# Decoder layer on one core: the second part with a new order of its products, banks shared anew, one set of operations for the three norms, and the second norm on ScalarE

### What does this kernel compute?

```python
x = layernorm(x + attention(x))                       # first part; its norm is norm 1
# cross attention: D = 64 rows are projected, 8 heads of 64 columns
q, k, v = Wq @ x + bq, Wk @ ctx + bk, Wv @ ctx + bv   # per sequence, (64, 512)
p = softmax(q_h @ k_h.T / sqrt(64))                   # per head, 64 x 64
x = layernorm(x + Wo @ concat(p @ v_h) + bo)          # norm 2
# routed layer of 8 experts
routing = softmax(x @ gate_w.T)                       # (tokens, 8)
out = (x * (routing @ in_scale)) @ sign(weight).T * (routing @ out_scale) + bias
x = layernorm(x + out)                                # norm 3
```

### What does the change do?

Five things change, all in the second part. TensorE's list gets a new order, and which products share a bank is dealt anew, with the waits that this needs. Norm 2 is applied by ScalarE as a scale and an offset, in place of VectorE's subtract and multiply. GpSimd makes the scales and offsets of norm 1 of tile s + 2, norm 2 of tile s - 3 and norm 3 of tile s - 6 in one set of four operations on up to three columns, at the head of a step. The statistics of norm 1 and its application are made two tiles further ahead. The lists of VectorE and ScalarE are put in a new order to match; the router's maximum and exponential move into the step of the logits.

```diff
-BANK_V, BANK_K, BANK_Q, BANK_XS, BANK_Y, BANK_CROSS = 0, 2, 4, 4, 6, 6
-BANK_ROUTE, BANK_X2, BANK_SIGN, BANK_IN, BANK_LOGIT, BANK_OUT = 0, 0, 1, 2, 3, 6
+BANK_V, BANK_K, BANK_Q, BANK_CROSS, BANK_XS, BANK_Y = 0, 2, 4, 4, 6, 6
+BANK_X2, BANK_LOGIT, BANK_SIGN, BANK_IN, BANK_ROUTE, BANK_OUT = 0, 0, 1, 2, 3, 3
...
-        norm_const = sb(two, "norm_const", [P, 3])
+        norm_const = sb(two, "norm_const", [P, 3, 3])
...
+        def power_call(k, t):
+            return t + (0, 5, 8)[k]
...
            def project_v(t):
+                if t >= 4:
+                    pe.wait_ge(r_exp_done, t - 3)
...
            def project_k(t):
+                    pe.wait_ge(out_scale_copied, t - 4)
-                if t >= 4:
-                    pe.wait_ge(r_exp_done, t - 3)
...
            def project_q(t):
-                    pe.wait_ge(x_shifted, t)
+                    pe.wait_ge(q_copied, t)
+                if t >= 3:
+                    pe.wait_ge(sum2_done, t - 2)
...
            def score_x(t):
+                if t == 0:
+                    pe.wait_ge(resid_added, 4 * ALL)
+                else:
+                    pe.wait_ge(x_shifted, t)
+                if t >= 2:
+                    pe.wait_ge(y_copied, t - 1)
...
            def weigh(t):
                 pe.wait_ge(x_normed, t + 1)
-                if t == 0:
-                    pe.wait_ge(resid_added, 4 * ALL)
-                else:
-                    pe.wait_ge(sum2_done, t)
+                pe.wait_ge(x_shifted, min(t + 2, TILES))
+                if t >= 1:
+                    pe.wait_ge(y_copied, t)
...
            def cross(t):
-                if t >= 2:
-                    pe.wait_ge(out_scale_copied, t - 1)
+                if live(t + 2):
+                    pe.wait_ge(q_copied, t + 3)
+                if t >= 1:
+                    pe.wait_ge(sum2_done, t)
...
            def turn_x2(t):
-                    pe.wait_ge(routing_copied, t)
+                    pe.wait_ge(r_exp_done, t)
...
            def logits(t):
-                if live(t + 3):
-                    pe.wait_ge(k_copied, t + 4)
-                else:
-                    pe.wait_ge(r_exp_done, t)
...
             def route(t):
                 pe.wait_ge(routed, t + 1)
                 if live(t + 4):
-                    pe.wait_ge(xv_copied, t + 5)
+                    pe.wait_ge(k_copied, t + 5)
+                if t >= 1:
+                    pe.wait_ge(out_scale_copied, t)
...
            def scale_in(t):
-                elif t >= 1:
+                if t >= 1:
                     pe.wait_ge(u_done, t)
...
             def scale_out(t):
-                if live(t + 2):
-                    pe.wait_ge(y_copied, t + 3)
-                else:
-                    pe.wait_ge(sum2_done, TILES)
-                    pe.wait_ge(out_scale_copied, t)
+                pe.wait_ge(routing_copied, t + 1)
...
             over_groups(pe, iteration, finish)
...
                     project_v(s)
                 if live(s):
                     project_k(s)
-                if live(s - 4):
-                    route(s - 4)
-                if live(s - 2):
-                    weigh(s - 2)
-                if live(s):
                     project_q(s)
                 if live(s - 5):
                     sign_product(s - 5)
                 if live(s - 3):
                     turn_x2(s - 3)
+                if live(s - 2):
+                    weigh(s - 2)
+                if live(s - 4):
+                    route(s - 4)
+                if live(s - 3):
+                    logits(s - 3)
                 if live(s - 4):
                     scale_in(s - 4)
                     scale_out(s - 4)
-                if live(s - 3):
-                    logits(s - 3)
                 if live(s):
                     score_x(s)
                 if live(s - 2):
...
             def apply_first(t):
-                act.wait_ge(offset_done[0], t + 1)
+                act.wait_ge(offset_done, power_call(0, t) + 1)
                 apply_norm(0, resid[:, t, :], resid[:, t, :], x1_done)
...
+            def apply_second(t):
+                if t >= 2:
+                    act.wait_ge(x2_turned, t - 1)
+                    act.wait_ge(x2_biased_done, t - 1)
+                act.wait_ge(offset_done, power_call(1, t) + 1)
+                apply_norm(1, x2[:, t % 2, :], xsum2[:, :], x2_done)
...
             def finish(n):
+                apply_first(2)
...
             over_groups(act, iteration, finish)
 
             for s in range(1, STEPS):
-                if live(s - 4):
-                    route_exponential(s - 4)
                 if live(s) and s > 1:
                     copy_v(s)
+                if live(s - 3):
+                    apply_second(s - 3)
                 if live(s - 1):
                     x_exponential(s - 1)
-                if live(s) and s > 1:
-                    apply_first(s)
+                if live(s - 3):
+                    copy_x2(s - 3)
+                if live(s - 2):
+                    copy_y(s - 2)
                 if live(s - 4):
                     copy_route(s - 4)
                 if live(s - 6):
                     apply_last(s - 6)
-                if live(s - 2):
-                    copy_y(s - 2)
                 if live(s - 3):
-                    copy_x2(s - 3)
+                    route_exponential(s - 3)
                 if live(s - 4):
                     copy_out_scale(s - 4)
                     split_u(s - 4)
+                if live(s + 2):
+                    apply_first(s + 2)
...
             def stats_landed(k, t):
                 dve.wait_ge(norm_step[k], 2 * t + 1)
-                if not isinstance(t, int) or t >= 1:
-                    dve.wait_ge(rstd_done[k], t)
-                    if k != 1:
-                        dve.wait_ge(offset_done[k], t)
+                if t >= 1:
+                    dve.wait_ge(var_done, 2 * power_call(k, t - 1) + 2)
...
-            def apply_second(t):
-                if t >= 2:
-                    dve.wait_ge(x2_turned, t - 1)
-                    dve.wait_ge(x2_biased_done, t - 1)
-                dve.wait_ge(rstd_done[1], t + 1)
-                v.tensor_scalar(x2[:, t % 2, :], xsum2[:, :], moments[:, 1, 0:1], rstd[:, 1:2],
-                                ALU.subtract, ALU.mult).then_inc(x2_done, 1)
...
                 sign_tile(1)
+                first_stats(2)
...
             over_groups(dve, iteration, finish)
+            first_stats(3)
             for s in range(1, STEPS):
-                if live(s - 4):
-                    route_max(s - 4)
+                if live(s - 3):
+                    add_cross(s - 3)
+                    dve.wait_ge(sum2_done, s - 2)
+                    stats_of(1, s - 3, xsum2[:, :])
+                if live(s - 3):
+                    stats_landed(1, s - 3)
+                    moments_of(1)
                 if live(s - 1):
                     x_shift(s - 1)
                 if live(s - 4):
                     route_rows(s - 4)
-                if live(s - 3):
-                    add_cross(s - 3)
-                    dve.wait_ge(sum2_done, s - 2)
-                    stats_of(1, s - 3, xsum2[:, :])
                 if live(s):
                     copy_k(s)
-                if live(s - 3):
-                    stats_landed(1, s - 3)
-                    moments_of(1)
+                    copy_q(s)
                 if live(s - 1):
                     x_sums(s - 1)
-                if live(s - 3):
-                    apply_second(s - 3)
-                if live(s):
-                    copy_q(s)
                 if live(s - 5):
                     scale_signed(s - 5)
-                if live(s + 1):
-                    first_stats(s + 1)
+                if live(s - 3):
+                    route_max(s - 3)
+                if live(s + 3):
+                    first_stats(s + 3)
                 if live(s - 4):
                     scale_u(s - 4)
                 if live(s - 5):
                     last_stats(s - 5)
...
-                gp.memset(norm_const[:, k:k + 1], value).then_inc(constants_set, 1)
+                gp.memset(norm_const[:, k, :], value).then_inc(constants_set, 1)
...
-            def power(k, t, used):
...
+            def power(call, first, second, last):
+                tiles = [(k, t) for k, t in enumerate((first, second, last)) if t is not None]
+                cols = slice(tiles[0][0], tiles[-1][0] + 1)
+                if first is not None:
+                    pool.wait_ge(norm_step[0], 2 * first + 2)
+                    if first >= 1:
+                        pool.wait_ge(x1_done, first)
+                if second is not None:
+                    pool.wait_ge(norm_step[1], 2 * second + 2)
+                    if second >= 1:
+                        pool.wait_ge(x2_done, second)
+                if last is not None:
+                    pool.wait_ge(norm_step[2], 2 * last + 2)
+                    if last >= 1:
```

(87 more changed lines are left out.)

### Where does the old version spend its time?

The page is one execution under the profiler, slowest core; times in us unless marked ns, Lnnn a source line. Parts: engine busy times, 40 slices in busy tenths (PEclk is TensorE's granted clock), DMA queues, the critical chain, the costliest instruction groups (busy, mean ns, idle before and its releaser), DMA issues.

```text
span 1332.5 us, 25962 instructions
## 1 busy us (share of the span) xinstructions
PE 1224.7 (92%) x9952; PEld 1015.2 (76%) x9952; DVE 830.7 (62%) x1413; ACT 568.1 (43%) x994; POOL 638.2 (48%) x610
## 2 busy tenths in 40 slices
PE   7799999999999999999999999999999998788875
PEld 6688788878887888778887788788878887666664
DVE  6567655665556555645564656555665556789983
ACT  4344334434444444444444444334434445245552
POOL 5533644354435353635354533544354433367774
PEclk9899999999999999999999999999999999989996
DMA  6100110000100010001000100010000002001110
GB/s 218 50 1 1 37 48 1 1 33 1 48 1 33 1 48 1 32 1 48 0 1 33 48 1 1 33 48 1 0 32 1 0 1 68 26 27 65 51 40 34
DMA packets 12879, 37.26 MB, mean 28 GB/s; under 512 B 2736, under 2 KB 3376, under 8 KB 10848
## 3 DMA queue, kind: packets, MB, share of 16 engines
q1 hardware_dynamic: 12768, 35.61, 7.7%
HBM read 31.41 MB, written 4.19 MB: 27 GB/s over the span
## 4 chain that ended last, share of the span: by engine, by line
PE 62%; DVE 20%; issue 8%; ACT 6%; POOL 3%; DMA 0%; DVEq 0%; SPq 0%; ACTq 0%; POOLq 0%
PE ps L332 13%; PE ps L331 13%; PE ps L333 13%; PE ps L365 5%; ACT v_high L636 5%; PE ps L367 5%; PE ps L366 5%; DVE prob L885 3%; DVE row_max L891 3%; PE ps L355 2%; PE ps L356 2%; PE ps L342 2%; DVE v_low L826 2%; DVE prob L895 2%; DVE o_low L826 2%
## 5 line engine op out<-in xcount | busy, mean ns | idle before, releaser
L1197 POOL TENSOR_TENSOR swapped<-swapped,const 128x512 f32<-128x512 f32 x160 | 207.2, 1295 | 433.8 <-ACT swapped L636 431.2
L636 ACT ACTIVATE swapped<-ps 64x512 f32<-64x512 f32 x320 | 189.9, 593 | 436.4 <-PE ps L333 396.8
L331 PE MATMUL ps<-x_high,w_high 128*128 128x512 f32 x768 | 302.7, 394 | 5.6 <-DVE by_cos L875 4.1
L332 PE MATMUL ps<-x_low,w_high 128*128 128x512 f32 x768 | 299.6, 390 | 2.5 <-issue 2.3
L333 PE MATMUL ps<-x_high,w_low 128*128 128x512 f32 x768 | 299.9, 390 | 0.0
L875 DVE TENSOR_TENSOR by_cos<-ps,const 128x512 f32<-128x512 f32 x160 | 110.6, 692 | 271.3 <-ACT swapped L636 204.5
L365 PE MATMUL ps<-wo_high,o_high 128*128 128x512 f32 x512 | 210.8, 412 | 40.4 <-DVE o_low L826 40.4
L367 PE MATMUL ps<-wo_high,o_low 128*128 128x512 f32 x512 | 203.6, 398 | 0.0
L366 PE MATMUL ps<-wo_low,o_high 128*128 128x512 f32 x512 | 203.5, 397 | 0.0
L1205 POOL TENSOR_TENSOR q_rot<-by_cos,swapped 128x512 f32<-128x512 f32 x128 | 167.0, 1305 | 13.5 <-DVE by_cos L875 4.1
L331 PEld LDWEIGHTS ps<-x_high,w_high 128*128 128x128 f32 x768 | 144.7, 188 | 35.7 <-DVE by_cos L875 4.8
(11 more groups left out here) (106 smaller groups left out, 1786.1 us busy)
## 6 DMA issues: line engine op xcount, KB each, us to landing
stage<-in_wqkv SPq DMA_DIRECT2D x7, 1536.0 KB, 6.8
stage<-in_wo SPq DMA_DIRECT2D x8, 1024.0 KB, 4.9
resid<-in_x SPq DMA_DIRECT2D x4, 1024.0 KB, 12.6
ctx_t<-in_ctx SPq DMA_DIRECT2D x16, 256.0 KB, 3.0
out<-final SPq DMA_DIRECT2D x16, 256.0 KB, 2.4
stage<-in_wqkv SPq DMA_DIRECT2D x1, 1280.0 KB, 8.5
raw_w<-in_f_w SPq DMA_DIRECT2D x1, 1024.0 KB
stage<-in_wqkv SPq DMA_DIRECT2D x1, 256.0 KB, 3.4
```

The lines of the kernel that those rows point to most:

```text
L331: mm(acc, w_high[:, k, cols], x_high[:, k, tok], start=(k == 0), stop=False)
L332: mm(acc, w_high[:, k, cols], x_low[:, k, tok], start=False, stop=False)
L636: return nc.scalar.activation(dst, src, ACT.Copy)
L1197: gp.tensor_tensor(part, part, sin.unsqueeze(1).to_broadcast([P, 8, T]), ALU.mult)\
```

### What were the times without the change?

| | before |
|---|---|
| median of 3 executions | 1337.56 us (1335.4 to 1338.81) |
| profiled execution's own time | 1334.24 us |
| its span in the trace | 1332.5 us, 25962 instructions |
| busy, share of the span | PE 92%, VectorE (DVE) 62%, GpSimd (POOL) 48%, ScalarE (ACT) 43% |
| softmax of the second part, from 1100 us on: exponential on ACT, mean of one | 628 ns |
| sum on DVE behind it, mean of one | 658 ns |
| its reciprocal on DVE, mean of one | 204 ns |
| u_low on POOL, mean of one | 1271 ns |
| xsum on POOL, mean of one | 1268 ns |

### Did it help?

New time over old: 1.0129, so slower.

The changed kernel is slower: 1355.72 us median (1347.54 to 1358.69, 4 executions) against 1337.17 us before, ratio 1.0129 with a 95% interval of 1.0083 to 1.0176, so 18.5 us more by the medians. The profiled execution took 1358.69 us with a span of 1356.8 us; its span is 24.3 us above the one before, so differences read from these two traces come out higher than the 18.5 us of the medians.

What follows compares the result with a forecast made beforehand. VectorE bounds the 9.79 us step, then a GpSimd loop at 9.0 to 9.1: 7 to 8 us less over ten steps, filling and drain 1 to 3 less, start about 1 back; about 9 in all, 1328.5 us (1320 to 1336).

Steps and rivals of the forecast that it cites:

- the loop that was to hold the step at 9.0 to 9.1 us: Repeating steps: GpSimd's norm through ScalarE, VectorE and back to GpSimd, about 8.5 us, near 9.0 with some nine hand-overs.
- VectorE set the pace before: Repeating steps of the second part: VectorE busy 19.01 us in 20, about 9.3 us of each 9.79 us step.
- an operation of 1.09 us: Repeating steps: the second norm leaves VectorE's list, with the small wait for its scale.
- The prediction's 8.5 us: Repeating steps: the work claimed to be left for VectorE per step once the second norm is gone.
- the split of u: Repeating steps: one of three GpSimd additions, each nearly 1.28 us, counted before GpSimd reaches the next norm.
- the 7.2 that the prediction had for it: Repeating steps: GpSimd's norm around to its last addition, part of the about 8.5 us loop before hand-overs.
- the power in its loop: Repeating steps: GpSimd's power for scale and offset, 0.56 us, within about 1.3 us with three small operations.
- Filling and drain: Filling and draining steps: GpSimd's two saved powers and the earlier router exponential gain 1 to 3 us.
- the longer start: Start of the second part: the early statistics give about 1 us back.
- The rival named in the prediction: Repeating steps: TensorE waits for second norm's transpose, step 9.8 us or more, 1341 us; slower by over 0.3% given 0.08.

### Why was the prediction wrong?

The prediction was 1328.5 us, faster by 9; measured were 1355.7 us, slower by 18.5. The main cause of the outcome is a list that the prediction never looked at, SyncE's. It issues loads and stores in one order, and the load of the next context tile stands behind the store of the tile that is done. The change put ScalarE's third norm, which the store waits for, behind the copies of the transposed x2, of y and of the routing, where before it stood ahead of the first two. So the load, issued 5.5 us ahead of its first product before, was now issued 1.0 us before TensorE was ready for it (1241.76 and 1242.74 us). TensorE waited 21.4 us for loads in nine steps (not at all before), and its granted clock over 1190 to 1280 us fell from 1.00 to 0.89.

Two steps of the prediction failed. Its sum had no term for the load: it put that wait at nothing without a reason. And it closed the loop that was to hold the step at 9.0 to 9.1 us through the wrong operations.

- The load: with SyncE's list altered alone, so that a load no longer stands behind its own step's store, the changed kernel took 1345.4 us: 10.3 of the 18.5 us by the medians. With the third norm put ahead of the copies instead, it took 1346.4 us. And in the kernel before, moving that one operation behind two copies alone gave 1358.3 us, with 21.8 us of the same waiting. So the waits for the load come from this place in ScalarE's list, and need neither the new order of the products nor the new banks.
- In the trace of the changed kernel the load was issued 0.47 us after the store (1241.29 and 1241.76 us) in whose wait it had stood. The Trainium skill, page "DMA: Bandwidth & Descriptors", section "Anatomy of one DMA — SWDGE (gpsimd) path", states that DMA engines do not wait on semaphores, and that any such wait happens on the issuing sequencer before dispatch. The trace agrees, for loads that SyncE issues, where that section describes those of GpSimd.
- The loop: the prediction said that VectorE set the pace before, that the change takes an operation of 1.09 us per step from it, and that a loop through GpSimd would then hold the step. The first two were right: VectorE's busy time per step fell from 9.3 us (of 9.79) to 8.4 with the loads out of the way. (The prediction's 8.5 us does not follow from its own 9.3 less 1.09, which is 8.2.) The third was right in kind and closed wrongly: with the loads out of the way the step was 10.31 us, above the 9.79 of before. The prediction went from GpSimd's norm around to its last addition and on to the next norm through the split of u, 1.28 us in its sum. The chain closes through VectorE instead: its last statistics of a step wait for GpSimd's last addition, and they stand ahead of the cross addition and the second norm's statistics in VectorE's list. From these statistics to GpSimd's next norm it was 2.73 us (1208.62 to 1211.35); the rest of the turn, 7.6 us, was near the 7.2 that the prediction had for it without hand-overs.
- With the last addition put ahead of the bias addition in GpSimd's list, on top of the early loads, the step fell to 9.2 us at full clock and the kernel to 1336.7 us, another 8.8 us by the medians and the level of before (ratio 0.9984, 0.9965 to 1.0002). That this step is close to the forecast 9.0 to 9.1 us confirms nothing: it took two edits that the prediction did not have, and what holds the step then was not taken apart.
- The new banks did make TensorE wait, 12.2 us in eight steps with the loads ahead, for VectorE's addition behind the cross product. With the last addition early as well it was 2.0 us, with the same banks: these waits followed from the loop.
- The prediction counted the power in its loop with 0.56 us, as over a single column; over three columns it took 0.86. In the step taken apart this cost at most 0.15 us, since VectorE's own list was as long but for that.
- Filling and drain were forecast to gain 1 to 3 us together, less 1 us for the longer start. In the traces the changed kernel is 1.2 us later at tile 3, and its drain lost 3.9 us (27.3 to 31.2): the new order has the logits, 1.88 us at the low clock there (0.65 over the drain with the loads ahead; 1.04 us at full clock), ahead of the scaling products that the next to last group of sign products waits for. With the old order in the drain the trace shows 29.0 us; the median fell by 2.3 us, within the spread of the two measurements. What is left, 1.7 us, lies ahead of the first two of the drain's three groups of sign products (0.6 and 1.1 us); its cause stays open.
- The rival named in the prediction, TensorE waiting for the second norm's transpose, was there but small: 2.2 us in all from 1190 to 1300 us of the changed kernel, and 6.8 us in eight steps with the loads ahead, steps that the loop above held.

### What carries over to other kernels?

Before moving an operation in an engine's list, follow what is released by it to every in-order list behind it, the one that issues transfers too: an operation whose result is only stored can hold back a load that the next step needs. When a full engine is relieved, the step falls only to the next loop; find it by writing down, for every engine, the last operation of its list and what that waits for, and closing the loop through each of them, not only through the engine that looks longest. The order of a pipeline's middle steps can cost in its drain, where nothing hides a late product.

### What did the runs show of the hardware that was not expected?

GpSimd's power on 128 partitions grows with its few columns: 0.61 us over one, 0.70 over two, 0.86 over three in the changed kernel, while its small additions and multiplications took 0.19 us over three columns and 0.20 to 0.22 over one. In the kernel before, the power over one column took 0.56 us.

The waits for the load did not cost their length. Over nine steps TensorE waited 21.4 us for loads, but the nine steps took 104.3 us against 93.6 with the loads ahead, 10.7 us more. Two steps of the changed kernel, from addition to addition (windows):

```profile
core 0: us, PE busy (x) PEld busy (x) DVE busy (x) ACT busy (x) POOL busy (x), PEclk, DMA share, GB/s
1234.03:1244.34 10.31, 7.93 (x194) 6.41 (x194) 8.42 (x21) 6.25 (x12) 6.13 (x9) 1.00 0.11 30
...
1256.60:1270.18 13.58, 10.31 (x194) 8.51 (x194) 8.61 (x20) 6.25 (x12) 6.12 (x9) 0.75 0.15 40
```

In the first, TensorE stood for 1.7 us waiting for loads, and the step took no longer than one with the loads ahead, in which TensorE stood 1.5 us for VectorE instead. In the second it stood for 3.3 us, the clock was 0.75, and the same products kept it busy 2.4 us longer. Of the nine steps the three at clock 1.00 took 10.31 or 10.32 us, and the six at 0.74 to 0.86 took 11.1 to 13.6. So the loads cost time in the steps in which the clock fell. How far the longer waits and how far the slower products made these steps longer was not measured apart, and the waits for loads are not the only thing behind which the clock fell: with the loads ahead one step at 0.85 took 11.07 us.

In the step that began with a wait of 3.08 us, sign products followed each other every 0.43 us for most of the group, where they had come every 0.23 us in the step before, at clock 1.00. The Trainium skill, page "TensorE: Matmul & The Clock Gate", section "Part 1: The HAM clock gate", has two levels of this clock, 1.2 and 2.4 GHz, and the lower one for an array that idles. The two spacings, nearly 2 to 1, agree with the two levels.
